# An attention stage whose leaky slope is added by accumulating DMAs, with the rise clamped on GpSimd

## The edit

`prepare` writes a third row, `steep` = 0.9 times the attention share of the pixel, beside `share` (0.1 times it). In `attend` ScalarE's Relu pass (`rise`) is gone. GpSimd computes min(steep, 3e38) and then max with -own over each half of the columns, and issues a DMA that adds `share` onto the result in place. The other's logit then lacks the own part, which is constant in a row. The bar is one operation over all 3136 columns, the mask is taken in two halves, the second starting from the first's maximum, and the merge's operations are spread among mask, normalisation and reciprocal. ScalarE's copies of the scores wait for the halves of the mask one by one. The image's steep row is loaded to all partitions in two halves for each image.

```diff
+                nc.vector.tensor_scalar(shares[C * b:C * (b + 1), 2 * PER + b:2 * PER + b + 1], half_ps[C * b:C * (b + 1), 0, 0:1],
+                                        1.0 - SLOPE, None, ALU.mult).then_inc(chain, 1)
...
+            def load_steep(b, k):
+
+                sp.dma_start(steeps[:, k * HALF:(k + 1) * HALF],
+                             steep[bass.ds(b * N + k * HALF, HALF)].partition_broadcast(P)).then_inc(steep_in[k], 16)
+
+            def next_steep(t, k):
+
+                gate(sp, clamped, t.count(2, k + 1), sp_passed)
+                load_steep(t.batch(1, 1), k)
...
-            def add_slope(t, passed):
-
-                pool.wait_ge(rises_ready, t.count(1, 1))
-                if passed is not None:
-                    pool.wait_ge(barred, passed.count(1, 1))
-                width = POOL_COLS // 2
-                for k in range(2):
-                    if k == 1:
-                        pool.wait_ge(doubt_ready, t.count(1, 1))
-                    m = masked[:, t.ring, k * width:(k + 1) * width]
-                    nc.gpsimd.tensor_tensor(m, m, shares[:, t.half, k * width:(k + 1) * width], ALU.add).then_inc(logits_ready, 1)
+            def clamp(t, k):
+
+                at = t.c if t.c < TILES - 1 else OWN
+                cols = slice(k * HALF, (k + 1) * HALF)
+                nc.gpsimd.tensor_scalar(masked[:, t.ring, cols], steeps[:, cols], -NEVER, minus_own[:, t.half, at:at + 1],
+                                        ALU.min, ALU.max).then_inc(clamped, 1)
+                gate(pool, clamped, t.count(2, k + 1), pool_passed)
+                pool.dma_start(masked[:, t.ring, cols], shares[:, t.half, cols], accum_op=ALU.add).then_inc(slope_in[t.par], 16)
+
+            def clamp_high(t, passed):
+
+                if t.c == 0:
+                    gate(pool, steep_in[1], t.batch(16, 16), pool_passed)
+                if passed:
+                    gate(pool, barred, passed.count(1, 1), pool_passed)
+                clamp(t, 1)
+
+            def clamp_low(t, used, beside):
+
+                if t.c == 0:
+                    gate(pool, steep_in[0], t.batch(16, 16), pool_passed)
+                    gate(pool, own_ready, t.batch(2, 2), pool_passed)
+                if used:
+                    gate(pool, turned, used.count(T_GROUPS, T_GROUPS), pool_passed)
+                if beside:
+                    gate(pool, doubt_ready, beside.count(1, 1), pool_passed)
+                clamp(t, 0)
 
             def body(tile):
-                if tile(0):
-                    add_slope(tile(0), tile(1))
+                here, coming = tile(0), tile(-1)
+                if here:
+                    clamp_high(here, tile(1))
+                if coming:
+                    clamp_low(coming, tile(RING - 1), here)
...
-            def rise(t, used):
-
-                if used is not None:
-                    act.wait_ge(turned, used.count(T_GROUPS, T_GROUPS))
-                at = t.c if t.c < TILES - 1 else OWN
-                nc.scalar.activation(masked[:, t.ring, :], shares[:, t.half, :], ACT.Relu, bias=own[:, t.half, at:at + 1],
-                                     scale=STEEP / SLOPE).then_inc(rises_ready, 1)
+                nc.scalar.activation(minus_own[:, t.half, 0:TILES - 1], rows[:, t.half, 0:TILES - 1, C], ACT.Identity,
+                                     bias=att_bias[:, 0:1], scale=-1.0).then_inc(own_ready, 1)
+                nc.scalar.activation(minus_own[:, t.half, TILES:TILES + 1], rows[:, t.half, TILES:TILES + 1, C], ACT.Identity,
+                                     bias=att_bias[:, 0:1], scale=-1.0).then_inc(own_ready, 1)
 
             def copy_scores(t, quad, used):
 
                 act.wait_ge(scored, t.count(SCORED, SCORED_FREE + PER * (quad + 1)))
                 if used is not None:
-                    act.wait_ge(masked_ready, used.count(1, MASKED_FREE + 1))
+                    if quad == 0:
+                        act.wait_ge(low_masked, used.count(1, 1))
+                    else:
+                        act.wait_ge(masked_ready, used.count(1, MASKED_FREE + 1))
...
-                    rise(coming, tile(RING - 1))
...
-                    copy_scores(coming, 1, None)
+                    copy_scores(coming, 1, tile(1))
...
             def bar(t):
 
-                low, high = scores[:, t.par, 0:POOL_COLS], scores[:, t.par, POOL_COLS:N]
-                step(nc.vector.tensor_scalar(low, low, bound[:, 0:1], 0.0, ALU.subtract, ALU.min))
-                nc.vector.scalar_tensor_tensor(high, high, bound[:, 0:1], shares[:, t.half, POOL_COLS:N],
-                                               ALU.subtract, ALU.min).then_inc(barred, 1)
-
-            def mask(t):
-
-                gate(dve, logits_ready, t.count(2, 2), dve_passed)
+                s = scores[:, t.par, :]
+                nc.vector.tensor_scalar(s, s, bound[:, 0:1], 0.0, ALU.subtract, ALU.min).then_inc(barred, 1)
+
+            def mask_low(t):
+
+                gate(dve, slope_in[t.par], t.same_par(32, 32), dve_passed)
                 gate(dve, barred, t.count(1, 1), dve_passed)
-                m = masked[:, t.ring, :]
-                nc.vector.tensor_tensor_reduce(m, m, scores[:, t.par, :], -1.0, -NEVER, ALU.add, ALU.min,
-                                               minus_top[:, t.ring:t.ring + 1]).then_inc(masked_ready, 1)
+                m = masked[:, t.ring, 0:HALF]
+                nc.vector.tensor_tensor_reduce(m, m, scores[:, t.par, 0:HALF], -1.0, -NEVER, ALU.add, ALU.min,
+                                               low_top[:, t.par:t.par + 1]).then_inc(low_masked, 1)
+
+            def mask_high(t):
+
+                gate(dve, low_masked, t.count(1, 1), dve_passed)
+                m = masked[:, t.ring, HALF:N]
+                nc.vector.tensor_tensor_reduce(m, m, scores[:, t.par, HALF:N], -1.0, low_top[:, t.par:t.par + 1],
+                                               ALU.add, ALU.min, minus_top[:, t.ring:t.ring + 1]).then_inc(masked_ready, 1)
...
+                here, coming, passed = tile(0), tile(-1), tile(1)
                 if here:
                     n = search(here, 1)
-                if tile(1):
-                    mask(tile(1))
+                if passed:
+                    mask_low(passed)
                 if here:
-                    merge(here, n)
+                    n = top_first(here, n)
+                if passed:
+                    mask_high(passed)
+                if here:
+                    n = drop_first(here, n)
                 if tile(NORM_LAG):
                     normalise(tile(NORM_LAG))
+                if here:
+                    n = top_second(n)
                 if tile(3):
                     invert_total(tile(3))
+                if here:
+                    n = lower_bound(n)
+                    n = set_bound(n)
+                    count_above(here, n)
```

More of the change, by code:

```diff
@@ L342, in _, with prepare @@
             each_half(dve, body)
-def prepare(nc, x, conv, bias, W_emb, W_att, feat, unit, base, half_sq, share, table):
+def prepare(nc, x, conv, bias, W_emb, W_att, feat, unit, base, half_sq, share, steep, table):
     conv_rows, base_rows = conv.rearrange("b c n -> (b c) n"), base.rearrange("b c n -> (b c) n")
@@ L354, in prepare @@
     TW = PER * ROWLEN
-    STORES = 3 + 3 * PER
+    STORES = 4 + 3 * PER
+    ROWS = 3 * PER
     with ExitStack() as stack:
@@ L364, in prepare @@
         table_sb = enter(nc.sbuf_tensor("table_sb", [TCOLS, 2, PER, TSTEP, ROWLEN], FP32))
-        half_sb = enter(nc.sbuf_tensor("half_sb", [2 * PER, N], FP32))
+        half_sb = enter(nc.sbuf_tensor("half_sb", [ROWS, N], FP32))
         stats = enter(nc.sbuf_tensor("stats_p", [P, NCH, 6], FP32))
@@ L368, in prepare @@
         eps = enter(nc.sbuf_tensor("eps_p", [P, 1], FP32))
-        halves = enter(nc.sbuf_tensor("halves", [P, 2 * PER], FP32))
-        shares = enter(nc.sbuf_tensor("shares", [P, 2 * PER], FP32))
+        halves = enter(nc.sbuf_tensor("halves", [P, ROWS], FP32))
+        shares = enter(nc.sbuf_tensor("shares", [P, ROWS], FP32))
         to_table = enter(nc.sbuf_tensor("to_table", [P, PER, ROWLEN], FP32))
@@ L434, in _ @@
                     sp.dma_start(share[rows].rearrange("(b n) -> b n", n=N), half_sb[PER:2 * PER, :]).then_inc(stored[par], 16)
+                    sp.dma_start(steep[rows].rearrange("(b n) -> b n", n=N), half_sb[2 * PER:ROWS, :]).then_inc(stored[par], 16)
             for par in range(2):
@@ L454, in _ @@
                                         SLOPE, None, ALU.mult).then_inc(chain, 1)
-            dve.wait_ge(chain, 3 + 3 * PER)
+                nc.vector.tensor_scalar(shares[C * b:C * (b + 1), 2 * PER + b:2 * PER + b + 1], half_ps[C * b:C * (b + 1), 0, 0:1],
+                                        1.0 - SLOPE, None, ALU.mult).then_inc(chain, 1)
+            dve.wait_ge(chain, 3 + 4 * PER)
             dve.sem_clear(chain)
@@ L523, in _ @@
```

(68 more changed lines are left out.)

## The program it belongs to

```python
p = pts / max(norm(pts, axis=1), 1e-12)               # pts: (32, 3136, 32)
dist = sq + (-2 * einsum('bnc,bmc->bnm', p, p)) + sq.T
_, nn_idx = top_k(-dist, 16)
nbr = pts[bidx, nn_idx]
e, e_n = pts @ W_emb + b_emb, nbr @ W_emb + b_emb
logits = leaky_relu(concat([e, e_n]) @ W_att + b_att, negative_slope=0.1)
agg = sum(nbr * softmax(logits, axis=2), axis=2)
y = concat([pts, agg]) @ W_conv + b_conv
```

## Where the time went without the edit

| what | before |
|---|---|
| time, median of 3 runs | 11882.48 us (11870.54 to 11883.2) |
| the profiled execution: time, span | 11878.96 us, 11877.3 us |
| VectorE busy | 10249.3 us (86%) |
| ScalarE busy | 10170.5 us (86%) |
| TensorE busy, weight loads | 8897.7 us (75%), 6354.6 us (54%) |
| GpSimd busy | 3194.5 us (27%) |
| mean granted TensorE clock | 0.955 |
| mean DMA rate over the span | 40 GB/s |

### One profiled run, no edit

The page is one execution under the profiler, slowest core; times in us unless marked ns, Lnnn a source line. Parts: engine busy times, 40 slices in busy tenths (PEclk is TensorE's granted clock), DMA queues, the critical chain, the costliest instruction groups (busy, mean ns, idle before and its releaser), DMA issues. The chain is left out here.

```text
span 11877.3 us, 322193 instructions
## 1 busy us (share of the span) xinstructions
PE 8897.7 (75%) x114762; PEld 6354.6 (54%) x114762; DVE 10249.3 (86%) x23918; ACT 10170.5 (86%) x11593; POOL 3194.5 (27%) x2042
## 2 busy tenths in 40 slices
PE   4885577777777777777777777777777777777775
PEld 3664355555555555555555555555555555555553
DVE  1001599999999999999999999999999999999997
ACT  3332499999999999999999999999999999989986
POOL 1221022222222222222222222222222222222221
PEclk9887799999999999999999999999999999999998
DMA  8666700000000000000000000000000000000003
GB/s 205 172 178 188 223 3 17 17 17 17 17 17 16 17 16 17 17 4 17 17 17 17 17 17 17 17 17 17 17 17 9 12 17 17 17 17 17 17 4 133
DMA packets 220615, 480.72 MB, mean 40 GB/s; under 512 B 139588, under 2 KB 147396, under 8 KB 202436
## 3 DMA queue, kind: packets, MB, share of 16 engines
q1 hardware_dynamic: 196740, 362.84, 12.1%
q0 software_dynamic: 22272, 96.36, 2.6%
HBM read 353.59 MB, written 105.50 MB: 39 GB/s over the span
## 5 line engine op out<-in xcount | busy, mean ns | idle before, releaser
L875 POOL TENSOR_TENSOR masked<-masked,shares_a 128x784 f32<-128x784 f32 x1600 | 2983.5, 1865 | 7344.5 <-DVE rest L1191 4228.4
L1120 DVE MAX8 found<-scores 128x8 f32<-128x224 f32 x11200 | 3479.7, 371 | 213.9 <-ACT scores L1022 183.4
L1049 ACT ACTIVATE turned_sb<-psum 128x512 f32<-128x512 f32 (+1 forms) x5600 | 2946.4, 573 | 497.2 <-PE psum L928 435.6
L930 PE MATMUL psum<-ident_a,masked 128*128 128x128 f32 x19200 | 2646.9, 282 | 915.9 <-ACT turned_sb L1049 890.7
L930 PEld LDWEIGHTS psum<-ident_a,masked 128*128 128x128 f32 x19200 | 2370.7, 194 | 1370.8 <-issue 1370.5
L1159 DVE CUSTOM_DVE_ANT_0 masked<-masked,scores 128x3136 f32<-128x3136 f32 x800 | 2720.8, 3401 | 0.2 <-DVE scores L1151 0.2
L1022 ACT ACTIVATE scores<-psum 128x1568 f32<-128x1568 f32 x1600 | 2374.4, 1484 | 199.9 <-DVE minus_top L1159 166.2
L1034 ACT ACTIVATE masked<-masked,minus_top 128x3136 f32<-128x3136 f32 x800 | 2363.5, 2954 | 0.0
L1014 ACT ACTIVATE masked<-shares_a,own 128x3136 f32<-128x3136 f32 x800 | 2328.1, 2910 | 1.0
L928 PE MATMUL psum<-ident_a,masked 128*128 128x128 f32 (+1 forms) x10400 | 1759.9, 284 | 533.6 <-ACT turned_sb L1049 500.2
L928 PEld LDWEIGHTS psum<-ident_a,masked 128*128 128x128 f32 (+1 forms) x10400 | 1103.7, 139 | 1292.8 <-issue 1216.2
(11 more groups left out here) (146 smaller groups left out, 6224.2 us busy)
## 6 DMA issues: line engine op xcount, KB each, us to landing
w_in<-in_L_conv_weight_dram POOLq DMA_DIRECT2D x392, 144.0 KB, 3.4
w_in<-in_L_conv_weight_dram SPq DMA_DIRECT2D x392, 144.0 KB, 3.5
points<-unit SPq DMA_DIRECT2D x128, 392.0 KB
shares_a<-share SPq DMA_DIRECT2D x32, 1568.0 KB
windows<-xg SPq DMA_DIRECT2D x42, 928.0 KB, 13.9
xg<-padded SPq DMA_DIRECT2D x16, 812.0 KB, 18.2
table<-table_sb SPq DMA_DIRECT2D x32, 404.2 KB
rows<-table SPq DMA_DIRECT2D x32, 396.0 KB
```

Source lines behind the costliest of these rows:

```text
L875: nc.gpsimd.tensor_tensor(m, m, shares[:, t.half, k * width:(k + 1) * width], ALU.add).then_inc(logits_ready, 1)
L930: last = nc.tensor.matmul(out, block, ident[:], start=True, stop=True)
L1049: nc.scalar.activation(turned_sb[0:high, t.par, g * GROUP:g * GROUP + width // P, :].rearrange("p a b -> p (a b)"), ps[0:high, bank:bank + ...
L1120: n = step(nc.vector.max(found[:, t.par, c, :], scores[:, t.par, c * PART:(c + 1) * PART]))
```

## Measured

Run time went down by 2.4%.

The kernel after takes 11590.9 us (median of 4 runs, 11583.34 to 11598.23) against 11882.84 us for the kernel before beside it: the ratio is 0.9756, 95% interval 0.9739 to 0.9772. That is 292 us less. The forecast was 720 us less.

The account below looks back on a forecast made before the run. VectorE's work per tile was taken as the bound; -1.05 + 0.2 - 0.15 is -1.0 us, with 0.1 left for new stalls -0.9 us a tile, times 800 is -720 us: 11,160 us, range 10,980 to 12,200.

Parts of the forecast that it names:

- VectorE's list as the bound before the change: In the attention stage, VectorE's work for one tile sets the time: 96% busy, 12.8 us a tile, ScalarE close behind at 95%.
- the terms of that list: On VectorE, one operation for the bar's two saves about 1.05 us a tile; the mask in halves costs about 0.2 us.
- VectorE's wait for ScalarE's score copies: In attention, 0.2 us a tile; most should go as ScalarE loses its 2.91 us Relu pass, counted as -0.15 us.
- New stalls: An allowance of 0.1 us a tile for new stalls, taking the sum from -1.0 to -0.9 us a tile.
- The ways to a slower time: Two risks in attention, GpSimd's clamp and the DMA queue; the chance of a slower kernel was put at 0.29.
- The clamp: On GpSimd: at the old addition's rate, 3.7 us for 1568 columns; VectorE might wait 1.5 us twice a tile, near 13,600 us.
- The queue: Second risk: plain transfers would take about 11 us a tile; if accumulating costs much more than copying, the queue binds.

## Review

### Why the forecast had the direction and not the size

**The main cause.** The kernel becomes faster because VectorE, whose list of work set the period of a tile, does the bar in one operation: 1.81 us of its list where two took 2.71. The second of the two also read the share and took 1.84 us for 1568 columns; the one operation that is left reads the scores alone and takes 1.83 us for 3136. With the bar alone put back into two operations the kernel took 12,080 us, 489 more than after the change and 1.8% more than before it, although ScalarE still had no Relu to do; there VectorE's own work in a tile was as long as before the change (12.38 us, 12.40 before). Only 292 us of the saving arrive because waits take back 0.6 us of the 0.98 us by which VectorE's own work in a tile got shorter.

**VectorE's list as the bound before the change, and the terms of that list: right.** Forecast were -1.05 us for the bar and +0.2 for a mask in two halves; measured were -0.89 and +0.15. The bar was mis-sized by little: it was taken as the sum of two durations, 2.85 us, but the second starts before the first has ended, and they fill only 2.71 us. The merge's steps, spread among other work, gave 0.15 us and 0.10 us of gaps that were not counted; both stay with the bar put back. Together the list fell by 0.98 us where -0.85 was forecast.

**VectorE's wait for ScalarE's score copies: wrong, and the step that failed.** The forecast said that most of this wait, 0.2 us a tile, should go once ScalarE is relieved of its 2.91 us pass. It rose to 0.58 us, so a term of -0.15 came out as +0.37. ScalarE's busy time was not what made it late; its place in a loop was. VectorE's count of doubts releases TensorE, which has the second half's scores behind it in its list; ScalarE waits for those, then does its exponential and copies, and only then the score copy that VectorE needs one tile later. In a usual tile VectorE's own work is 11.40 us, and this loop of 23.35 us for two tiles, 11.67 each, is the longer one. With only TensorE's list reordered, so that those scores come 0.8 us earlier, the wait fell to 0.26 us a tile and the kernel to 11,368 us, 223 less. Even so it is above the 0.21 us of before: no run shows ScalarE's relief taking any of it away. The profile of before had shown one link of the loop, TensorE's wait of 898 us in all for that count, and the forecast read ScalarE's busy share instead:

```profile
L914 PE MATMUL psum<-ones,above 128*1 128x1 f32 x1600 | 150.8, 163 | 898.0 <-DVE rest L1191 898.0
```

**New stalls, 0.1 us a tile: too little.** The accumulating DMAs cost VectorE 0.23 us a tile, nearly all in one tile of each image, where it waits some 6 us. There the next image's load comes in one burst onto the same DMA engines, and the DMAs that land in 7 us elsewhere take 14 to 17. With only 32 of 1568 columns accumulated the kernel took 11,308 us, 283 less; 187 of these are that wait, and some 64 the tile where the program's loop turns. With the load issued in seven pieces the wait fell from 187 to 41 us, but the time only by 89. What makes the loop's turn longer under this traffic (6.2 us over the median, 2.2 without it) is not settled. At 14 of the 16 turns in the kernel after the change TensorE stands idle for 3.7 to 6.1 us, for nothing that the profile shows, and never that long with only the 32 columns; a later arrival of instructions would do it, but no run changed that alone.

**The two losses account for the gap.** With both taken away, the accumulating DMAs cut to 32 columns and TensorE's list reordered, the kernel took 11,098 us, 773 less than before: close to the 720 us that the forecast's sum gave. Some of that closeness is luck: VectorE's list is there 1.10 us a tile shorter than before, where 0.85 was forecast, and its waits are 0.12 us longer, where 0.05 less was forecast. So what the sum lacked were waits; the work taken off VectorE it put rather too low.

**The ways to a slower time: not taken.** The clamp was priced at up to 3.7 us if it kept the old addition's rate; it took 1.56 us, inside the 2.17 us of a half of the searches, and those did not suffer (374 ns for a MAX8, 371 before). The queue did not bind as a whole either: two DMAs a tile of 7.2 us each fit into the usual tile, since a result is wanted over a tile later; it bound only beside the burst.

### What to carry to other kernels

When the busiest engine's list is cut, look for the next loop, not for the next busiest engine: follow what each wait in one period waits for until the chain closes, over two periods if need be, and compare its length with the list that will be left. A matmul that waits for another engine holds what stands behind it in TensorE's list, here scores behind a wait of 1.36 us; what doesn't need the answer can go ahead of it. Here DMAs whose results VectorE needs kept the DMA engines 74% busy, and one burst of prefetches was enough to make them late by 7 to 10 us; the mean DMA share does not show that.

### What the runs showed of the hardware

The accumulating DMAs took more engine time per byte than the other transfers of their queue. In the kernel before, the software queue moved 96.36 MB in 2.6% of 16 engines' span, about 19.5 KB in a microsecond of one engine. The accumulating DMAs add 1284.6 MB and bring the queue to 58.6% of the span; the difference is about 12.4 KB in a microsecond, so about 1.6 times the engine time per byte. Those other transfers go from or to DRAM, in packets of other sizes, and no run copies from SBUF to SBUF without adding; so the share of the adding itself is not shown.

GpSimd's clamp, with one tensor input, took 1562 ns for 1568 columns, its old addition, with two, 1865 ns for 784: 1.0 ns a column against 2.4.

The issue of an accumulating DMA stretches beside the bar. One issue beside it and one beside the mask, from the timeline of the kernel after:

```profile
6006.92 1.99 POOL L903 DMA_DIRECT2D masked<-shares_a  x1 [0.58 <-POOL masked L900]
6006.95 1.82 DVE L1193 TENSOR_SCALAR scores<-scores,bound 128x3136 f32<-128x3136 f32 x1
...
6011.14 0.88 POOL L903 DMA_DIRECT2D masked<-shares_a  x1 [0.58 <-POOL masked L900]
```

An issue takes 0.88 us (median of the 839 not beside a bar), but where the bar starts within 0.1 us of it, 1.99 us (361 of them), and it ends 0.13 us after the bar; nearly all of the other 400, which meet a bar at another moment, also end 0.09 to 0.13 us after it. With the bar's 1568 columns in 1.01 us, such an issue takes 1.17 us and again ends 0.13 us after it. The bar takes its 1.82 us all the same, also where the issue began first. The Trainium skill, in "SBUF — State Buffer", section "Who interferes with whom", says that VectorE in a two-port mode, which a `tensor_scalar` can enter, shuts GpSimd out of the port that it needs to write descriptors; the trace agrees in the issue's end following the bar's.
